# Casts on ScalarE, low halves on VectorE, products and weighings by graph, new orders on all engines

**Profile.** How to read it: one execution, slowest core, us unless ns; L and a number is a source line. 1 busy time by engine, 2 the same in 40 slices (tenths; PEclk the granted TensorE clock), 3 DMA queues, 4 the chain that set the end, 5 groups by cost and what they waited for, 6 DMA issues and landing times.

```text
span 56.8 us, 1154 instructions; the slowest of 8 cores (55.7 to 56.8 us)
## 1 busy us (share of the span) xinstructions
PE 51.6 (91%) x395; PEld 47.3 (83%) x395; DVE 41.4 (73%) x130; ACT 33.9 (60%) x71; POOL 29.7 (52%) x34
## 2 busy tenths in 40 slices
PE   1999499999999999999999999999999999999800
PEld 0342487999899999999999999999999999989600
DVE  2028959999573904996985999999989999348620
ACT  4403344369297996927849979979979670234000
POOL 4003700622999689898999696699540000005300
PEclk9999999999999999999999999999999999999996
DMA  0589799995000000000000000000000000000892
GB/s 0 205 241 148 279 277 323 309 309 219 6 0 12 6 0 0 0 0 0 0 0 0 17 0 0 0 0 0 0 0 0 0 0 0 12 0 0 317 359 64
DMA packets 3029, 4.40 MB, mean 77 GB/s; under 512 B 336, under 2 KB 1488, under 8 KB 3024
## 3 DMA queue, kind: packets, MB, share of 16 engines
q1 hardware_dynamic: 3024, 4.33, 24.6%
HBM read 3.28 MB, written 1.05 MB: 76 GB/s over the span
## 4 chain that ended last, share of the span: by engine, by line
PE 79%; DMA 10%; SPq 3%; DVE 2%; issue 1%; DVEq 0%
PE psum L608 66%; DMA w_raw<-in_w 10%; PE psum L697 6%; PE psum L648 3%; PE psum L731 3%; SPq L232 1%; DVE x_pair L571 1%; DVE w_hi L435 1%; SPq L238 1%; SPq L235 1%; PE psum L775 0%; PE psum L769 0%; DVEq L570 0%
## 5 line engine op out<-in xcount | busy, mean ns | idle before, releaser
L299 POOL TENSOR_TENSOR rstd<-mv,minus_half 128x2 f32<-128x2 f32 x8 | 7.2, 901 | 8.0 <-DVE mv L460 8.0
L451 DVE BATCH_NORM_STATS2 stats<-x_pair 128x6 f32<-128x256 f32 x16 | 6.0, 417 | 2.8 <-DMA x_pair<-in_x 2.6
L337 ACT ACTIVATE h<-x_pair,shift,rstd 128x256 f32<-128x256 f32 x12 | 6.6, 596 | 1.8 <-DVE shift L467 1.8
L324 POOL TENSOR_TENSOR x_pair<-x_pair,agg 128x512 f32<-128x512 f32 x1 | 1.3, 1292 | 9.8 <-ACT agg L415 9.8
L319 POOL TENSOR_TENSOR feat_lo<-feat,feat_hi 128x512 fp32r<-128x512 f32 x4 | 5.4, 1353 | 1.1 <-DVE feat_hi L517 1.1
L620 PE MATMUL psum<-zeros 128*128 128x512 bf16 x12 | 4.4, 540 | 1.2 <-DVE zeros L427 1.2
L608 PE MATMUL psum<-w_hi,feat_lo 128*128 128x256 f32 x32 | 5.4, 292 | 0.0
L608 PE MATMUL psum<-w_hi,feat_hi 128*128 128x256 f32 x32 | 5.3, 288 | 0.0
L309 POOL TENSOR_TENSOR x_pair<-x_pair,b_all 128x512 f32<-128x512 f32 x4 | 5.2, 1295 | 0.0
L608 PE MATMUL psum<-w_lo,feat_hi 128*128 128x256 f32 x32 | 5.1, 282 | 0.0
L366 ACT ACTIVATE feat<-psum,first 128x256 f32<-128x256 f32 x8 | 3.4, 476 | 2.9 <-PE psum L608 2.9
(11 more groups left out here) (98 smaller groups left out, 150.4 us busy)
## 6 DMA issues: line engine op xcount, KB each, us to landing
x_pair<-in_x SPq DMA_DIRECT2D x4, 256.0 KB, 4.6
w_raw<-in_w SPq DMA_DIRECT2D x3, 256.0 KB, 5.8
qk<-in_qkT SPq DMA_DIRECT2D x2, 256.0 KB, 7.1
out<-x_pair SPq DMA_DIRECT2D x4, 128.0 KB, 2.2
out<-x_pair SPq DMA_DIRECT2D x2, 256.0 KB, 2.5
aT<-in_adjT SPq DMA_DIRECT2D x3, 128.0 KB, 6.0
wv_raw<-in_wv SPq DMA_DIRECT2D x1, 256.0 KB, 6.7
first<-in_first SPq DMA_DIRECT2D x1, 134.0 KB, 3.9
```

The costliest lines, as they stand in the source:

```text
L299: pool.tensor_tensor(rstd[p][:], mv[p][:, :, 1], minus_half[:], ALU.pow).then_inc(rstd_made[layer], 1)
L337: nc.scalar.activation(dst[p][:, g], x_pair[p][:, g], ACT.Relu, bias=shift[p][:, g:g + 1], scale=rstd[p][:, g:g + 1]).then_inc(made, 1)
L451: last = nc.vector.bn_stats(stats[p][:, g, 0:6], x_pair[p][:, g, :])
```

**Starting point.**

| | us |
|---|---|
| median of 3 runs | 59.04 (58.56 to 60.92) |
| the profiled execution's own time | 58.55 |
| its span, slowest core (core 3) | 56.8 |
| spans of the eight cores | 55.7 to 56.8 |
| PE busy | 51.6 |
| DVE busy | 41.4 |
| ACT busy | 33.9 |
| POOL busy | 29.7 |

**Reference program.**

```python
h = maximum(layernorm(x), 0)                        # x: (64, 128, 256)
z = relu(adj @ (h @ W1) + b1)
z = relu(adj @ (z @ W2) + b2)
x = x + adj @ (z @ W3) + b3
h = maximum(layernorm(x), 0)
q, k = split(h @ Wqk, 2); v = h @ Wv
w = F**-0.5 * mask * sum(q * (adj @ (k * mask)), axis=-1)
x = x + softmax(w, axis=1)[:, :, None] * v
```

**Change tried.** Some casts (high halves of the adjacency of pairs 0 and 1, of w2 and w3, of o1 of pair 2, of o2 of pairs 1 and 3) are made on ScalarE instead of VectorE, and the high half of o1 of pairs 1 and 3 on VectorE instead of ScalarE. Some low halves (w3, wv, adjacency of pairs 0 and 1, o2 of pair 3) are made on VectorE instead of GpSimd. For pair 3, masked h and its low half are made on GpSimd. b3 is added graph by graph for pairs 0 and 3, t is a product by graph for pair 2, the weighings are steps by graph, and the orders of all engines, of loads and of stores, and the banks, are new.

```diff
-HIGH_FROM_PSUM = {"o1": (1, 3), "o2": ()}
-BY_CHUNK = {"o1": (0,), "o2": ()}
+BY_CHUNK = {"o1": (0, 1, 2), "o2": (0, 1)}
+T_BY_GRAPH = (2,)
...
 STORE_ORDER = """
-graph:4 pair:1 graph:5 pair:0 graph:6 graph:7
+graph:4 pair:1 pair:0 graph:5 graph:7 graph:6
 """
 SP_ORDER = """
-x:0 x:1 first:0 adj:1 weight:w1 weight:w2 x:2 adj:2 weight:w3 x:3 adj:3 qk:0 qk:1 b3:0 weight:wv
+x:0 x:1 first:0 adj:1 weight:w1 weight:w2 x:3 adj:3 weight:w3 x:2 adj:2 qk:0 qk:1 b3:0 weight:wv
 """
 PE_ORDER = """
-warm:12 zT:0/0 zT:1/1 o1:0/2 o1:1/3 s2:0/4 s2:1/5 o2:0/6 zT:3/7 o2:1/0 o1:3/1 zT:2/2 s3:0/3 s2:3/4 x1:0/5 o1:2/7
-o2:3/6 s3:1/1 s2:2/3 x1:1/0 s3:3/2 o2:2/4 m:0/5 h2T:0/7 x1:3/6 agg:0/1 m:1 s3:2/3 h2T:1/0 agg:1/4 x1:2/2 h2T:3/6 t:0/7
-t:1/3 t:3/5 h2T:2/1 agg:3/2 agg:2/4 t:2/0 v:4/6 v:3/3 turn_w:0/2 v:0/1 v:1/4 turn_p:0/7 v:2/5 v:5/0 v:6/2 v:7/7
+warm:12 zT:0/6 zT:1/7 o1:0/0 o1:1/6 s2:0/1 s2:1/2 zT:3/5 o2:0/0 o2:1/3 o1:3/1 zT:2/0 s3:0/2 s2:3/7 x1:0/4 o1:2/5
+o2:3/4 s3:1/7 s2:2/3 x1:1/6 s3:3/2 o2:2/3 m:0/0 h2T:0/1 x1:3/7 m:1 h2T:1/3 s3:2/6 agg:0/7 agg:1/4 x1:2/1 h2T:3/5 t:0/6
+t:1/2 t:3/4 h2T:2/0 agg:3/5 agg:2/1 tg:4/6 tg:5/0 v:4/4 turn_w:0/6 v:3/7 v:0/0 turn_p:0/5 v:1/3 v:2/2 v:5/6 v:7/3
+v:6/7
 """
 ACT_ORDER = """
-center:0 zT_hi:0 zT_hi:1 o1:0 o1:1 s2:0 h:3 s2:1 zT_hi:3 o2:0 h:2 o1:3 zT_hi:2 s3_hi:0 o2:1 qk_hi:0 s2:3 o1:2 o2:3
-qk_hi:1 s3_hi:1 s2:2 h2:0 h2m_hi:0 s3_hi:3 o2:2 h2:1 h2m_hi:1 m_hi:0 h2T_hi:0 s3_hi:2 h2:3 agg:0 h2T_hi:1 h2m_hi:3
-agg:1 h2T_hi:3 h2:2 h2m_hi:2 h2T_hi:2 agg:3 agg:2 exp:0 p_col:0 scale_v:0
+center:0 zT_hi:0 aT_hi:0 w_hi:w2 zT_hi:1 o1:0 o1:1 h:3 s2:0 w_hi:w3 qk_hi:0 s2:1 qk_hi:1 zT_hi:3 o2:0 h:2 o1:3 o2_hi:1
+s3_hi:0 aT_hi:1 zT_hi:2 o2:1 s2:3 o1:2 o1_hi:2 o2_hi:3 s3_hi:1 o2:3 h2:0 s2:2 h2m_hi:0 s3_hi:3 o2:2 h2:1 h2m_hi:1
+h2T_hi:0 m_hi:0 s3_hi:2 h2T_hi:1 h2:3 agg:0 agg:1 h2T_hi:3 h2m_hi:3 h2:2 h2m_hi:2 h2T_hi:2 agg:3 agg:2 exp:0 p_col:0
+scale_v:0
 """
 DVE_ORDER = """
-stats1:0 aggr1:0 minus_mean:0 stats1:1 aggr1:1 scale_aT:0 center:1 scale_aT:1 w_hi:w1 w_lo:w1 zT_lo:0 w_hi:w2 zT_lo:1 stats1:2 o1_hi:0 o1_lo:0
-stats1:3 aggr1:3 aggr1:2 o1_lo:1 shift1:3 aT_hi:0 w_hi:w3 w_hi:wv shift1:2 zT_lo:3 aT_hi:1 o2_hi:0
-o1_lo:3 s3_lo:0 zT_lo:2 o2_hi:1 x1:0 stats2:0 aT_hi:3 aggr2:0 o1_hi:2 o2_hi:3 o1_lo:2 s3_lo:1 shift2:0 x1:1 stats2:1
-aggr2:1 aT_hi:2 h2m_lo:0 s3_lo:3 shift2:1 o2_hi:2 x1:3 stats2:3 aggr2:3 h2m_lo:1 h2T_lo:0 shift2:3 s3_lo:2 m_lo:0 x1:2
-stats2:2 aggr2:2 h2T_lo:1 shift2:2 h2T_lo:3 weigh:1 h2m_lo:3 h2m_lo:2 h2T_lo:2 weigh:0 weigh:3 weigh:2 least:0 p_row:0
-out:3 out:4 out:2 out:5 out:6 out:7
+stats1:0 aggr1:0 minus_mean:0 stats1:1 aggr1:1 scale_aT:0 center:1 scale_aT:1 w_hi:w1 w_lo:w1 zT_lo:0 stats1:3 zT_lo:1
+aggr1:3 o1_hi:0 o1_lo:0 shift1:3 o1_hi:1 o1_lo:1 stats1:2 aT_hi:2 aggr1:2 w_lo:w3 aT_lo:0 shift1:2 w_hi:wv zT_lo:3
+w_lo:wv o2_hi:0 o1_hi:3 o1_lo:3 s3_lo:0 aT_lo:1 zT_lo:2 x1:0 stats2:0 aggr2:0 o1_lo:2 shift2:0 s3_lo:1 o2_lo:3 aT_hi:3
+x1:1 stats2:1 aggr2:1 h2m_lo:0 s3_lo:3 shift2:1 o2_hi:2 x1:3 stats2:3 aggr2:3 h2m_lo:1 h2T_lo:0 shift2:3 s3_lo:2
+m_lo:0 x1:2 stats2:2 aggr2:2 h2T_lo:1 weigh:0 shift2:2 h2T_lo:3 weigh:1 weigh:2 weigh:3 h2m_lo:2 h2T_lo:2 weigh:7
+weigh:6 weigh:4 weigh:5 least:0 p_row:0 out:4 out:3 out:2 out:5 out:7 out:6
 """
 POOL_ORDER = """
-pow1:0 pow1:1 w_lo:w2 pow1:3 pow1:2 w_lo:w3 aT_lo:0 add_b3:1 o2_lo:0 aT_lo:1 add_b3:0 qk_lo:0 minus_mask:0 o2_lo:1
-pow2:0 o2_lo:3 aT_lo:3 add_b3:3 pow2:1 qk_lo:1 o2_lo:2 pow2:3 aT_lo:2 add_b3:2 w_lo:wv pow2:2 add_v:0
+pow1:0 pow1:1 w_lo:w2 pow1:3 pow1:2 b3:6 b3:1 o2_lo:0 b3:0 add_b3:1 qk_lo:0 b3:7 o2_lo:1 pow2:0 qk_lo:1 aT_lo:3 pow2:1
+aT_lo:2 o2_lo:2 pow2:3 minus_mask:0 add_b3:2 h2m:3 pow2:2 h2m_lo:3 add_v:0
...
+        def ps_t(p, g):
+            return psum[:, bank["tg", GB * p + g], 0:F] if p in T_BY_GRAPH else by_graph("t", p)[:, g]
...
+            def add_b3_graph(n):
+                p, g = divmod(n, GB)
+                b3_ready(p, g + 1)
+                pool.tensor_tensor(x_pair[p][:, g], x_pair[p][:, g], b3_all[:], ALU.add).then_inc(b3_added[p], 1)
...
+            def h2m_whole(p):
+                pool.wait_ge(h2_made, GB * on_act["h2", p])
+                pool.tensor_tensor(s2[p][:], h[p][:], mask_col[:, GB * p:GB * (p + 1)].unsqueeze(2).broadcast_to([P, GB, F]), ALU.mult).then_inc(h2m_made, 1)
+
+            def h2m_low(p):
+                pool.wait_ge(h2m_hi_made, on_act["h2m_hi", p])
+                pool.wait_ge(h2m_made, on_pool["h2m", p])
+                pool.tensor_tensor(node_lo[p][:], s2[p][:], node_hi[p][:].bitcast(F32), ALU.subtract).then_inc(h2m_lo_made[p], 1)
...
             def o1_whole(p):
-                if on_act["o1", p] == 1:
-                    act.wait_ge(adj_loaded[0], 16)
+                act.wait_ge(adj_loaded[0], 16)
                 act.wait_ge(o1_done, on_pe["o1", p])
-                if p in HIGH_FROM_PSUM["o1"]:
-                    for c in range(C):
-                        nc.scalar.activation(feat_hi[p][:, c], by_chunk("o1", p)[:, c], ACT.Relu, bias=b1_col[:, c:c + 1]).then_inc(o1_hi_made[p], 1)
                 for c in range(C):
                     nc.scalar.activation(feat[p][:, c], by_chunk("o1", p)[:, c], ACT.Relu, bias=b1_col[:, c:c + 1]).then_inc(o1_made, 1)
+
+            def o1_high(p):
+                act.wait_ge(adj_loaded[0], 16)
+                act.wait_ge(o1_done, on_pe["o1", p])
+                for c in range(C):
+                    nc.scalar.activation(feat_hi[p][:, c], by_chunk("o1", p)[:, c], ACT.Relu, bias=b1_col[:, c:c + 1]).then_inc(o1_hi_made[p], 1)
+
+            def o2_high(p):
+                act.wait_ge(o2_done, on_pe["o2", p])
+                for c in range(C):
+                    nc.scalar.activation(feat_hi[p][:, c], by_chunk("o2", p)[:, c], ACT.Relu, bias=b2_col[:, c:c + 1]).then_inc(o2_hi_made[p], 1)
+
+            def aT_high(p):
+                act.wait_ge(adj_loaded[p], 16)
+                nc.scalar.activation(aT_hi[p][:], aT[p][:], ACT.Copy).then_inc(aT_hi_made[p], 1)
+
+            def weight_high(name):
+                act.wait_ge(weight_loaded[name], 16)
+                nc.scalar.activation(hi[name][:], raw[name][:], ACT.Copy).then_inc(weight_hi_made[name], 1)
...
+            def o2_low(p):
+                dve.wait_ge(o2_made, C * on_act["o2", p])
+                dve.wait_ge(o2_hi_made[p], C)
+                nc.vector.tensor_tensor(feat_lo[p][:], feat[p][:], feat_hi[p][:].bitcast(F32), ALU.subtract).then_inc(o2_lo_made[p], 1)
+
+            def aT_low(p):
+                dve.wait_ge(aT_hi_made[p], 1)
+                nc.vector.tensor_tensor(aT_lo[p][:], aT[p][:], aT_hi[p][:].bitcast(F32), ALU.subtract).then_inc(aT_lo_made[p], 1)
...
-            def weigh(p):
-
-                if on_dve["weigh", p] == 1:
+            def weigh(n):
+
+                p, g = divmod(n, GB)
+                if on_dve["weigh", n] == 1:
                     dve.wait_ge(minus_mask_made, 1)
                 dve.wait_ge(agg_made, on_act["agg", p])
-                dve.wait_ge(t_done, on_pe["t", p])
+                if p in T_BY_GRAPH:
+                    dve.wait_ge(tg_done, on_pe["tg", n])
+                else:
+                    dve.wait_ge(t_done, on_pe["t", p])
                 q, first = place[p]
-                for g in range(GB):
-                    n = p * GB + g
-                    last = nc.vector.scalar_tensor_tensor(out=agg[p][:, g], in0=by_graph("t", p)[:, g], scalar=minus_mask[:, n:n + 1],
-                                                          in1=agg[p][:, g], op0=ALU.mult, op1=ALU.mult, accum_out=w_col[q][:, first + g:first + g + 1])
-                last.then_inc(w_col_made, 1)
+                nc.vector.scalar_tensor_tensor(out=agg[p][:, g], in0=ps_t(p, g), scalar=minus_mask[:, n:n + 1], in1=agg[p][:, g], op0=ALU.mult,
+                                               op1=ALU.mult, accum_out=w_col[q][:, first + g:first + g + 1]).then_inc(w_col_made, 1)
...
+                    if before[0] == "o1":
+                        pe.wait_ge(o1_hi_made[before[1]], C)
+                    if before[0] == "o2":
+                        pe.wait_ge(o2_hi_made[before[1]], C)
...
+            def product_t_graph(n):
+
+                p, g = divmod(n, GB)
+                pe.wait_ge(h2T_hi_made, on_act["h2T_hi", p])
+                take_bank("tg", n)
+                terms = [(ps_t(p, g), feat_hi[p][:, c, g], feat_lo[p][:, c, g], hi["m"][:, c], lo["m"][:, c]) for c in range(C)]
+                passes(terms, ("high", "right"), first=True)
+                pe.wait_ge(h2T_lo_made, on_dve["h2T_lo", p])
+                passes(terms, ("left",), final=True).then_inc(tg_done, 1)
...
-                pe.wait_ge(w_col_made, max(on_dve["weigh", p] for p in SOFTMAX[q]))
+                pe.wait_ge(w_col_made, max(on_dve["weigh", GB * p + g] for p in SOFTMAX[q] for g in range(GB)))
```

(87 more changed lines are left out.)

**Forecast.** The prediction took TensorE as the limit and summed 59.0 - 0.3 (first 48 matmuls) - 0.2 (earlier softmax) + 0.2 (ScalarE's casts) = 58.7 us, range 57.9 to 59.6 us.

**Outcome.** Slower: a run takes 1.6% more time than it did.

The kernel after takes 59.66 us (median of 6 runs, 59.42 to 60.06), the kernel before 58.67 us; the ratio is 1.0157, with a 95% interval from 1.0119 to 1.0194. By that ratio the change makes the kernel slower by 0.9 us. One of the six runs of the kernel before, 60.92 us, fell into a slower state of the chip and is left out of the ratio; it is also one of the three behind the 59.04 us given for the kernel before. The profiled execution took 60.06 us, with a span of 58.3 us on its slowest core (core 2) and 56.8 to 58.3 us on the eight.

The account below looks back on a forecast made before the run.

Parts of the forecast that it names:

- What bounds the kernel: From 8.72 to 53.72 us TensorE is the limit, busy 44.95 of 45.00 us; new orders recover only its lost pace.
- The sum: Whole kernel: 59.0 us, less 0.3 and 0.2 us of gains, plus 0.2 us of hold-ups, gives 58.7 us.
- The step that failed: Beyond 8.72 us VectorE, ScalarE and GpSimd are off the path; taking about 3 us off GpSimd is worth nothing by itself.
- The gain of 0.3 us in the first 48 matmuls: The first 48 TensorE matmuls run some 0.9 us above best pace; the change recovers 0.3 us of it.
- ScalarE's extra casts: Casts between evictions can hold up o2 of pair 1 and o1 of pair 3 by 0.1 to 0.3 us each.
- The strongest way to end slower: Casts ahead of the second pair's evictions, 0.63 us each, open TensorE gaps in three or four places: 60.4 us.
- Softmax one product sooner: At the end, five value products instead of four lie behind the softmax; the last store saves perhaps 0.2 of 2.5 us.

**Why the prediction was wrong.**

**Main cause.** The kernel after is 0.9 us slower (ratio 1.0157) because two subtractions of VectorE with two SBUF operands now meet long GpSimd instructions, and wait for their end, with TensorE behind them. The low half of the adjacency of pair 1, moved to VectorE, took 1.43 instead of 0.42 us and held up that of zT behind it; the low half of o1 of pair 2, which VectorE made before the change too, took 1.70 instead of 0.69 us, since GpSimd's second low half of qk now came at that moment. TensorE paused for both, and lost 0.93 us by it. With the two steps put elsewhere in the lists of VectorE and GpSimd, and nothing else changed, the stretch of TensorE's list that holds both (from s3 of pair 0 to o2 of pair 2) fell from 12.06 us on the cores at full clock to 11.14 us and the ratio to 1.0018 (0.9979 to 1.0057); with GpSimd's additions and low halves of qk cut to one column, which leaves that work out, it fell to 11.04 us and the ratio to 0.9945.

**What bounds the kernel: right.** TensorE is the limit, and no order can give back more than its pauses. That also said how little could be won; how much could be lost was not asked.

**The sum.** It started from 59.0 us, the median of three runs of which one took 60.92 us; over six runs the kernel before takes 58.67 us. It charged 0.2 us for two hold-ups by ScalarE of 0.1 to 0.3 us each, which is their least (two of them are 0.2 to 0.6 us). Neither slip explains the miss: the sum had no term for a subtraction that waits. Of the work, GpSimd lost 3.4 us where 3 were forecast and ScalarE gained 1.7 where 3 were; VectorE's sum was to stay as it was and rose by 1.3 us, and waiting is booked in it as busy time (the four low halves of o1 alone took 4.6 us instead of four times 0.69).

**The step that failed: that none of the other engines is on the path beyond 8.72 us, so that moving 3 us of work off GpSimd costs nothing.** It took from the busy sums that VectorE has 8 us to spare, and for each moved subtraction the 0.69 us that one took in a place where no long GpSimd instruction ran. Idle time in the sum does not say that a result is there in time, and the duration was not a constant: 1.43 us instead of 0.42, 1.70 us instead of 0.69. The trace of before already had the sign: VectorE's cast of the adjacency of pair 1 took 1.03 us where that of pair 0 took 0.28 us, and it began under a GpSimd addition of b3; GpSimd's low half of the adjacency of pair 1 took 1.27 us where that of pair 0 took 0.72 us, and it began 0.02 us behind a VectorE subtraction. The rows on core 7 of the kernel before, VectorE's and then GpSimd's:

```profile
15.57 0.28 DVE L490 CAST aT_hi<-first 128x256 fp32r<-128x256 f32 x1
...
18.72 1.03 DVE L490 CAST aT_hi<-aT 128x256 fp32r<-128x256 f32 x1
...
21.46 0.69 DVE L508 TENSOR_TENSOR feat_lo<-feat,feat_hi 128x512 fp32r<-128x512 f32 x1 [1.38 <-ACT feat L366]
```

```profile
17.61 0.72 POOL L314 TENSOR_TENSOR aT_lo<-first,aT_hi 128x256 fp32r<-128x256 f32 x1
18.30 1.29 POOL L309 TENSOR_TENSOR x_pair<-x_pair,b_all 128x512 f32<-128x512 f32 x1
...
21.48 1.27 POOL L314 TENSOR_TENSOR aT_lo<-aT,aT_hi 128x256 fp32r<-128x256 f32 x1
```

None of these held TensorE up by much before, since nothing urgent stood behind them. The change kept the collisions and put urgent steps into them.

**The gain of 0.3 us in the first 48 matmuls: right in sign.** They took 6.33 us before and 6.14 after, 0.2 us less. That is the mean of eight cores in one execution of each, and the cores differ more (6.07 to 6.69 us before, 5.85 to 6.51 after), so the size is uncertain.

**ScalarE's extra casts, 0.2 us of cost ahead of o2 of pair 1 and o1 of pair 3: not seen.** On cores 4 to 7 TensorE has no pause there. What the stretch between the first 48 matmuls and s3 of pair 0 lost, 0.12 us net, is a pause of 0.24 us ahead of zT of pair 2, which takes the bank of o2 of pair 0 and waits for VectorE's high half of it. VectorE was late there by its cast of wv, 0.69 us under GpSimd's additions of b3. With these cut to one column the cast took 0.42 us, the pause 0.08 us and the stretch 5.09 instead of 5.23 us, so most of it goes back to GpSimd as well. The strongest way to end slower that the forecast named was such pauses, by ScalarE's casts and to 60.4 us; the sign and the kind were right there, the engine was not, and its chance of being slower by over 2% was 0.11 (measured 1.6%).

**Softmax one product sooner, 0.2 us off the end: wrong.** With a single product of 0.72 us behind the last t, the transpose of the weights waits for the last weighing: from the last v matmul before it to the first one after it, the chain has 0.25 us for the transpose, against 0.11 before. The last stretch grew by 0.17 us, and the time from the last VectorE step's start to the end of the span stayed near 2.9 us (2.85 before, 2.96 after, mean of eight cores). With the old end put back the kernel took 60.06 us, but by a new wait for a bank of 0.88 us, so that this term is read from the trace alone.

**The lower clock is not the main cause.** In each of the six runs of the kernel after, cores 0 to 3 show a mean granted clock of 0.972 to 0.985. In the profiled run it was 0.81 from about 14 to 19 us on cores 0 and 1, and a microsecond later on cores 2 and 3, and that stretch took 0.38 us longer than on cores 4 to 7. But the stretch behind it took 0.43 us less, as TensorE would have waited there for VectorE otherwise. With the same front and a clock of 0.995 or more, in the kernel with the old end put back, the two stretches came to the same sum (17.30 against 17.24 us). In the runs behind the ratios of the edited kernels these cores stayed at a mean of 0.988 or more, so the ratios 1.0018 and 0.9945 are those of kernels at the full clock. That the fall in them is not the clock's is shown by the kernel with only GpSimd's step moved: at the full clock, and with the first of the two pauses left, it still had 1.0109. Why the clock fell in the runs of the kernel after stays open.

**What to carry to other kernels.**

Before work goes from GpSimd to VectorE, ask of each moved instruction and of those behind it whether it reads two SBUF operands (or is an SBUF cast) and what GpSimd runs at that moment: price it at the rest of GpSimd's instruction plus most of its own time (0.30 of 0.42 us, 0.54 of 0.69 us here). What counted here were GpSimd's additions and subtractions of 128x256 and 128x512; its powers on 128x2 values held nothing up here. Within one form, look at the spread of durations in the trace of before, as the long ones point at such collisions even where they cost nothing yet. Steps that read PSUM may go under a long GpSimd instruction; here two edits of the lists gave back what the whole change had lost, to within the interval of the runs.

**What the runs showed of the hardware that had not been expected.**

- A VectorE subtraction of two SBUF operands that starts under a GpSimd subtraction of 128x512 ends 0.30 us (256 columns) or 0.54 us (512 columns) behind that instruction's end: 1.43 and 1.70 us instead of 0.42 and 0.69 us. With one operand in PSUM it took 0.69 us wholly under a GpSimd instruction. Under GpSimd's power on 128x2 values, 1.04 us long, one with two SBUF operands took its own 0.42 us.
- An SBUF to SBUF cast on VectorE is held too: 0.69 instead of 0.42 us for 128x512, and 1.03 instead of 0.28 us for 128x256.
- GpSimd is held in the same way: a GpSimd subtraction that began 0.02 us behind one of VectorE took 1.27 instead of 0.72 us.
- The four cores of one die went together to a granted clock of 0.81, between the two levels of 1.2 and 2.4 GHz, for 5.1 to 5.5 us, and back to 1.0 with TensorE as busy as before, while the other four stayed at 1.0. The Trainium skill ("TensorE: Matmul & The Clock Gate", section "Seeing it yourself") gives 13/16 of the full clock as the level to which a peak-current limiter takes a whole die; 13/16 is 0.8125, and the rows agree. From 14 to 18 us TensorE, VectorE and ScalarE were busy nearly all the time on both dies, so the rows do not say why one die fell.
- Behind a pause of TensorE the second matmul starts 0.22 us after the first instead of 0.12, so each of the two pauses cost 0.10 us on top of its own length. The first cost 0.61 us where 0.40 us were waited: 0.11 us more came from the next product, which waited for VectorE's later steps.
